# Four layers of a graph network on one core: the index columns of gathers and scatters come by SyncE's DMA queue

## What was changed

The copies on GpSimd go. SyncE moves the same index columns from the arrays to the small tiles, one DMA for each list and chunk: `fetch` waits until the indirect DMAs that last read the tile have landed, then issues, and GpSimd waits for the load. SyncE's loop is lengthened so that the gather's columns of a chunk are issued one step (in `conv_rpe` two steps) ahead of its other loads. In `conv_gat` and l3a the store of edge results moves from two to three chunks behind the loads. In `conv_rpe` the second list is first copied by ScalarE from the edge rows to an array of its own, once.

```diff
@@ class Rows
-        self.num_ready = s.sem("num_ready")
+        self.num_loaded = [s.sem(f"num_loaded{u}") for u in range(2)]
+    def fetch(self, sp, k):
+        if not k.first:
+            hold(sp, self.gathered[k.u], self.per * k.t)
+        for m, (_, _, _, lst) in enumerate(self.lists):
+            sp.dma_start(self.num[k.u][:, m, :], lst[:, bass.ds(k.i * TPC, TPC)]).then_inc(self.num_loaded[k.u], 16)
     def gather(self, pool, k):
         if not k.first:
             hold(pool, self.rows_free, k.n - 2)
-        for m, (_, _, _, lst) in enumerate(self.lists):
-            pool.tensor_copy(self.num[k.u][:, m, :], lst[:, bass.ds(k.i * TPC, TPC)]).then_inc(self.num_ready, 1)
-        hold(pool, self.num_ready, k.n * len(self.lists))
+        hold(pool, self.num_loaded[k.u], 16 * len(self.lists) * (k.t + 1))
@@ class Scatter
+    def fetch(self, sp, k):
+        if not k.first:
+            hold(sp, self.scattered[k.u], 16 * TPC * k.t)
+        sp.dma_start(self.num[k.u][:], self.lst[:, bass.ds(k.i * TPC, TPC)]).then_inc(self.snum_loaded[k.u], 16)
     def scatter(self, pool, k):
-        if not k.first:
-            hold(pool, self.scattered[k.u], 16 * TPC * k.t)
-        pool.tensor_copy(self.num[k.u][:], self.lst[:, bass.ds(k.i * TPC, TPC)]).then_inc(self.snum_ready, 1)
-        hold(pool, self.snum_ready, k.n)
+        hold(pool, self.snum_loaded[k.u], 16 * (k.t + 1))
         hold(pool, self.out_ready, k.n)
@@ conv_gat, SyncE (conv_gatv2 and conv_rgcn likewise)
-                def body(k, _, old):
+                def body(*ks):
+                    new, k, old, late = ks[0], ks[1], ks[4], ks[3]
+                    if new:
+                        rows.fetch(sp, new)
+                    if late:
+                        sct.fetch(sp, late)
                     if k:
                         sm.load(sp, k, dram["far_d"])
...
-                slots(sp, c.NCH, 2, body)
+                slots(sp, c.NCH, 4, body)
@@ conv_rpe
-        rows = Rows(s, [(x2, D, 0, c.idx_ss), (x2, D, D, c.edge_rows[:, :, ATTR].bitcast(I32))], P)
+        idx_far = s.sb("idx_far", [P, c.NT], I32)
+        rows = Rows(s, [(x2, D, 0, c.idx_ss), (x2, D, D, idx_far)], P)
...
-                def body(k):
-                    sm.load(sp, k, dram["far_s"])
-                slots(sp, c.NCH, 0, body)
+                sp.wait_ge(m["far_known"], 1)
+
+                def body(*ks):
+                    new, k, late = ks[0], ks[2], ks[5]
+                    if new:
+                        rows.fetch(sp, new)
+                    if late:
+                        sct.fetch(sp, late)
+                    if k:
+                        sm.load(sp, k, dram["far_s"])
+                slots(sp, c.NCH, 5, body)
...
+                act.activation(idx_far[:].unsqueeze(2), c.edge_rows[:, :, ATTR:EAW].bitcast(I32), ACT.Copy).then_inc(m["far_known"], 1)
```

More of the change, by code:

```diff
@@ L746, in __init__ @@
         self.scattered = [s.swdge_sem(f"scattered{u}") for u in range(2)]
-        self.snum_ready, self.out_ready = s.sem("snum_ready"), s.sem("out_ready")
+        self.snum_loaded = [s.sem(f"snum_loaded{u}") for u in range(2)]
+        self.out_ready = s.sem("out_ready")
+    def fetch(self, sp, k):
+        if not k.first:
+            hold(sp, self.scattered[k.u], 16 * TPC * k.t)
+        sp.dma_start(self.num[k.u][:], self.lst[:, bass.ds(k.i * TPC, TPC)]).then_inc(self.snum_loaded[k.u], 16)
     def scatter(self, pool, k):
-        if not k.first:
-            hold(pool, self.scattered[k.u], 16 * TPC * k.t)
-        pool.tensor_copy(self.num[k.u][:], self.lst[:, bass.ds(k.i * TPC, TPC)]).then_inc(self.snum_ready, 1)
-        hold(pool, self.snum_ready, k.n)
+        hold(pool, self.snum_loaded[k.u], 16 * (k.t + 1))
         hold(pool, self.out_ready, k.n)
@@ L1182, in _ @@
             def _(sp):
-                def body(k):
+                def body(*ks):
+                    new, k, late = ks[0], ks[1], ks[3]
+                    if new:
+                        rows.fetch(sp, new)
+                    if late:
+                        sct.fetch(sp, late)
+                    if not k:
+                        return
                     if not k.first:
@@ L1197, in body @@
                     fill_h.store(sp, k)
-                slots(sp, c.NCH, 0, body)
+                slots(sp, c.NCH, 3, body)
                 fill_h.done(sp, c)
@@ L1433, in conv_rpe @@
         m = s.sems("dve_step act_step ea_clear ea_rows ea_turned ea_ready h_ready h_turned hT_ready qkv_done qkv_out compat_ready "
-                   "turned vT_ready scored x_near_kept x_moved x_used")
+                   "turned vT_ready scored x_near_kept x_moved x_used far_known")
         with nc.Block() as block:
@@ L1690, in _, with body @@
             def _(sp):
-                def body(k, _, old):
+                def body(*ks):
+                    new, k, old, late = ks[0], ks[1], ks[4], ks[3]
+                    if new:
+                        rows.fetch(sp, new)
+                    if late and k_:
+                        sct.fetch(sp, late)
                     if k:
```

## What the kernel has to compute

```python
h = jnp.maximum(_layernorm(x, axis=-1), 0.0)
x = x + _L0_gnn_ref(h, edge_index, ...)      # softmax over a node's edges, weighted sum, tanh
h = jnp.maximum(_layernorm(x, axis=-1), 0.0)
x = x + _L1_gnn_ref(h, edge_index, ...)      # GATv2, batch norm, gelu
h = jnp.maximum(_layernorm(x, axis=-1), 0.0)
x = x + _L2_gnn_ref(h, edge_index, ...)      # attention grouped by source node
h = jnp.maximum(_layernorm(x, axis=-1), 0.0)
x = x + _L3_gnn_ref(h, edge_weight, ...)     # two rounds: messages, segment sum, GRU cell; batch norm

# the core of every layer: rows of two nodes per edge, a sum by node
swh = jax.ops.segment_sum(t[rel_type, src] * norm[:, None], dst, num_segments=N_NODES)
```

## Baseline

| what | value |
|---|---|
| median of 3 runs | 8265.7 us (8258.17 to 8304.77) |
| the profiled execution, its own time | 8249.66 us |
| its span | 8247.9 us |
| POOL busy | 5345.5 us (65%), 5757 instructions |
| DVE busy | 5320.3 us (65%), 9130 instructions |
| PE busy | 4445.0 us (54%) |
| ACT busy | 2479.1 us (30%) |
| granted clock of PE, mean | 0.615 |
| software DMA queue (indirect DMAs) | 150560 packets, 157.85 MB |

### One profiled run, no edit

The page is one execution under the profiler, slowest core; times in us unless marked ns, Lnnn a source line. Parts: engine busy times, 40 slices in busy tenths (PEclk is TensorE's granted clock), DMA queues, the critical chain, the costliest instruction groups (busy, mean ns, idle before and its releaser), DMA issues. The chain is left out here.

```text
span 8247.9 us, 75482 instructions
## 1 busy us (share of the span) xinstructions
PE 4445.0 (54%) x12486; PEld 2242.6 (27%) x12486; DVE 5320.3 (65%) x9130; ACT 2479.1 (30%) x4985; POOL 5345.5 (65%) x5757
## 2 busy tenths in 40 slices
PE   6954444443666666400056666666577776666630
PEld 2311111111222222100034444444344433333320
DVE  5757777775777777799256666666544445555544
ACT  1323333333333333333033333333222222222210
POOL 5776666664666666588777777777444446666655
PEclk9555555555666666655555555555687777777765
DMA  3432222222333333477211111111122221222149
GB/s 98 145 92 61 64 65 62 64 64 69 95 90 96 91 95 92 113 215 214 49 39 42 42 42 41 42 42 42 44 61 61 61 53 40 41 41 41 39 123 270
DMA packets 846532, 647.60 MB, mean 79 GB/s; under 512 B 656112, under 2 KB 684269, under 8 KB 846271
## 3 DMA queue, kind: packets, MB, share of 16 engines
q1 hardware_dynamic: 691399, 463.53, 19.6%
q0 software_dynamic: 150560, 157.85, 8.4%
q10 hardware_dynamic: 4512, 25.60, 1.1%
HBM read 385.69 MB, written 274.56 MB: 80 GB/s over the span
## 5 line engine op out<-in xcount | busy, mean ns | idle before, releaser
L731 POOL DMA_INDIRECT l_rows<-x,l_num x1176 | 1187.8, 1010 | 462.1 <-issue 300.1
L756 POOL DMA_INDIRECT o<-l_out,l_snum x392 | 409.9, 1046 | 369.3 <-DVEq L1270 259.3
L1373 POOL DMA_INDIRECT er_edge_rows<-eat,all_perm x392 | 532.4, 1358 | 144.8 <-issue 133.6
L756 POOL DMA_INDIRECT x<-l_out,l_snum x392 | 410.6, 1048 | 307.3 <-DVEq L1120 201.2
L731 POOL DMA_INDIRECT l_rows<-in_x,l_num x392 | 443.4, 1131 | 170.3 <-issue 89.6
L756 POOL DMA_INDIRECT g<-l3b_out,l3b_snum x392 | 397.3, 1014 | 204.3 <-POOL l3b_snum L752 90.0
L756 POOL DMA_INDIRECT xh<-l_out,l_snum x392 | 386.3, 985 | 217.3 <-issue 90.8
L731 POOL DMA_INDIRECT l3b_rows<-g_rows,l3b_num x392 | 389.0, 992 | 169.9 <-issue 89.6
L731 POOL DMA_INDIRECT l3a_rows<-xh,l3a_num x392 | 383.1, 977 | 171.2 <-issue 95.4
L684 ACT ACTIVATE l_ex<-l_ex 128x1024 f32<-128x1024 f32 x294 | 310.6, 1057 | 604.7 <-DVEq L680 604.7
L974 POOL DMA_INDIRECT pre_src_rows<-in_x,all_idx_src x392 | 387.5, 989 | 161.4 <-issue 127.9
(11 more groups left out here) (372 smaller groups left out, 12861.3 us busy)
## 6 DMA issues: line engine op xcount, KB each, us to landing
l_far<-far_d SPq DMA_DIRECT2D x196, 256.0 KB, 3.4
x<-ts_row SPq DMA_DIRECT2D x31, 812.5 KB, 4.3
d_xrow<-x SPq DMA_DIRECT2D x31, 812.5 KB, 4.4
l_far<-far_s SPq DMA_DIRECT2D x98, 256.0 KB, 3.2
o<-l_fill_o SPq DMA_DIRECT2D x97, 256.0 KB
g<-l_fill SPq DMA_DIRECT2D x97, 256.0 KB
xh<-l_fill_h SPq DMA_DIRECT2D x97, 256.0 KB
ts_xin<-in_x SPq DMA_DIRECT2D x31, 800.0 KB, 6.0
```

Source lines behind the costliest of these rows:

```text
L731: pool.indirect_dma_start(self.buf[k.u][:, j, at:at + w], None, table, bass.IndirectOffsetOnAxis(ap=self.num[k.u][:, m, j:j + 1], axis=0)) ...
L756: pool.indirect_dma_start(self.table, bass.IndirectOffsetOnAxis(ap=self.num[k.u][:, j:j + 1], axis=0), self.out[k.u][:, j, 0:self.cols], N ...
L1373: pool.indirect_dma_start(c.edge_rows[:, t, :], None, eat, bass.IndirectOffsetOnAxis(ap=c.perm[:, t:t + 1], axis=0)).then_inc(c.edges_gath ...
```

## On the chip

Change in run time: -1.6%.

| | before | after |
|---|---|---|
| median of 10 runs | 8267.2 us (8254.3 to 8310.2) | 8165.9 us (8086.1 to 8174.6) |
| ratio, with its 95% interval | | 0.984 (0.980 to 0.987) |
| profiled execution, its own time | 8249.7 us | 8169.9 us |
| its span | 8247.9 us | 8168.2 us |
| POOL busy | 5345.5 us | 5177.3 us |

The account below looks back on a forecast made before the run. Copies were taken to matter only where VectorE waits for what GpSimd issues, which is l3b. Gains of 150 there and 5 more, less 15 for stage heads, gave 140 us off: 8,125 us, range 8,070 to 8,205.

Parts of the forecast that it names:

- The gain in l3b: Second RGCN round: removing GpSimd's copies and self-waits frees 1.7 us a chunk, 167 us over 98 chunks, taken as 150.
- The cut: In l3b: gain lowered from 167 to 150 us, since TensorE's and ScalarE's answers would not shorten.
- Nothing in the two GAT stages and in l3a: GpSimd waits there for outputs (201 and 259 us) or free rows; saved time becomes longer waiting, gain about 0.
- In `conv_rpe` 0 to 20 us: `conv_rpe`: GpSimd nearly full, but VectorE waits 2.9 us a chunk for ScalarE's qkv copy, not gathers; gain 0 to 20 us.
- the sum: Whole kernel: 150 + 5 - 15 = 140 us off, giving 8,125 us.
- The stage heads: First gather of each of five stages waits for a DMA instead of a copy: 2 to 5 us each, about 15.
- SyncE's ordered waits as the way to slower: Waiting for landed gathers and scatters may delay l3b or `conv_gatv2` loads 1 us a chunk beyond the gain: about 8,330 us.
- the range: Whole kernel's time: 8,070 to 8,205 us around the expected 8,125 us.

## Looking back

### Why the prediction was right, and the term that it lacked

The main cause of the measured outcome is the edge loop of the second RGCN round (l3b). There GpSimd's stream of four gathers and four scatters bounded the chunk, and two copies with the waits for them were part of it. With them gone the loop went from 12.1 to 10.4 us a chunk, 166.8 us in 98 chunks, and with the change made in that loop alone the kernel took 8,083.8 us against 8,255.7 without it, both with the last node stage held to one order of work. In the changed kernel as it stands that last stage, which the change does not touch, gave part of it back, 77.4 us in the profiled run.

- The gain in l3b was put at 150 us: 1.7 us a chunk, cut from 167 because TensorE's and ScalarE's answers would not shorten. It was 166.8. The cut was not needed: VectorE's wait for rows fell from 1.75 us a chunk to under 0.1, and GpSimd's eight indirect DMAs, 1.00 us each with 0.30 before it, still fill the new chunk of 10.4 us. TensorE's answers did come sooner, against the reason given for the cut: its granted clock rose from 0.77 to 0.83 in the denser loop, and VectorE's wait for the gates' product fell from 0.83 to 0.53 us a chunk. With the gather's copies alone gone the gain was 77 us, so the savings add up, as they were summed: 0.79 measured for the gather's 0.83, 0.91 for the scatter's 0.87.
- Nothing in the two GAT stages and in l3a: right. The saved time became waiting for VectorE (201 to 359 us, 259 to 310), for free rows (249 to 352 us in l3a), and in the second GAT stage longer gathers. In `conv_rpe` 0 to 20 us, of which the sum took 5 without a reason: it was 0 to 3. GpSimd was nearly full there and VectorE did not wait for it; its wait of 2.9 us a chunk was the same before and after. A nearly full engine is not the bound while no other waits for it.
- The stage heads were put at 15 us; the second RGCN round began 10.3 us later, and with all the other stages as before the kernel was 11.2 us faster. At `conv_rpe` the first gather came 1.3 us after GpSimd's first instruction before and 5.5 after. Behind the heads the columns were in time, as forecast: GpSimd waited for a load of them once more, for 0.3 us, no longer than its usual gap.
- SyncE's ordered waits as the way to slower: they cost nothing that can be seen. In l3b SyncE stood 292 and 274 us of 800 waiting for landed gathers and scatters, and no engine waited for the loads behind them. With all but l3b changed the kernel was 6.6 us slower, which the heads cover. The 8,330 us named for this case do not follow from its own condition either: 1 us a chunk lost beyond the gain, over 98 chunks, is 8,364.
- What the sum lacked is the last node stage. It was taken as fixed, since the change does not touch it. But it can run in at least two orders, 270 or 347 us. By their times the changed kernel fell into the longer one in 6 of 10 runs, the kernel before rarely (3 of 39 runs at its top level, 22 some 40 us above the best, in an order that no trace shows, 14 at the best). With GpSimd's next add held until VectorE is done with its last, the changed kernel took 8,095.0 us, and with the longer order forced the kernel before took 8,335.4. Held to the good order on both sides the change is worth 161 us, 21 more than the 140 forecast; the medians show 101, 39 less. So the loop was forecast well and the number fell between two errors: one in the heads and the cut of the gain, one in the stage left out. That the range held is in part its width: both levels of the changed kernel, about 8,095 and 8,170 us, lie in it, whichever the executions had drawn.

The lock behind the two orders fits a page of the Trainium skill, "SBUF — State Buffer", section "SBUF: two separate sides": a GpSimd instruction that reads that memory and a VectorE instruction with two inputs in it exclude each other for the whole instruction, and the first to start wins. The trace agrees: alone 3.54 and 1.82 us, and 4.9 to 5.2 us for whichever came second. What follows for a loop with two buffers is what the runs here show.

Why the changed kernel draws the long order more often than the kernel before is not settled. In both profiled runs GpSimd's second add and VectorE's first one became ready together, at the end of GpSimd's first add; nothing was run that moves either of them by a little.

### What to carry to other kernels

When small helper work is taken off an engine, sum it only over the loops where another engine waits for that engine's output; there it counts in full, copies and self-waits alike, and elsewhere it turns into waiting or into longer indirect DMAs. Before a gain is read from a median, look at whether the runs lie on levels: a two-buffer loop whose engines exclude each other can settle in an order that keeps itself up, and an untouched stage can take back half of a gain, as in the profiled run here. One added wait, which held GpSimd up for 2.1 us at the second chunk and 2.1 at the last, made such a loop steady here, for both kernels.

### What the runs showed of the hardware

- A chunk's index columns (2 KB) land in 1.7 us (median, l3b) from SyncE's queue, and the issue takes SyncE 0.50 us. On GpSimd the same copy takes 0.2 to 0.3 us there, but with the wait for its own end it costs 0.8 to 0.9 us of its stream.
- In `conv_rpe` GpSimd's indirect DMAs took longer once the copies were gone: 1,100 in place of 1,022 ns for a gather and 1,058 in place of 986 for a scatter, some 88 us in all between 4,150 and 5,850 us (0.078 x 778 + 0.072 x 376). In `conv_gatv2` a gather went from 986 to 1,160 ns, in `conv_gat` the other way, from 1,131 to 1,004. Part of the freed time is thus booked as busy time and not as waiting; the stages' lengths hardly changed. What stretches them was not tested.
